# Layer 0 of a flamingo decoder on one core: norms, router, slots and scatter in one block, with the cross attentions' keys and values beside both

**Profiler page.** One profiled execution on the slowest core, in us unless ns is written; L12 is line 12 of the kernel. 1 busy time (PEld: TensorE's weight loads), 2 busy tenths in 40 slices (PEclk: granted clock), 3 DMA queues, 4 the chain that ended last, 5 costly groups with the idle time before them and its releaser, 6 DMA issues. The chain is left out here.

```text
span 3607.1 us, 60298 instructions
## 1 busy us (share of the span) xinstructions
PE 2863.9 (79%) x20178; PEld 1832.5 (51%) x20178; DVE 2156.6 (60%) x4946; ACT 1479.3 (41%) x3032; POOL 1108.7 (31%) x1494
## 2 busy tenths in 40 slices
PE   5488886376899994689947798999889649999993
PEld 4233334132455553433323585444468648888882
DVE  7699994677677775634478687888777610000003
ACT  5377773254223224589835453222245211111120
POOL 3211110377233335412298442000044431111110
PEclk7599996699899997589969899999989669999996
DMA  7866643499422223678300441000054221112204
GB/s 258 208 115 120 119 105 140 150 365 354 144 79 82 79 81 136 163 139 134 61 1 1 158 145 30 1 1 1 1 160 133 95 61 56 47 53 75 64 29 140
DMA packets 261417, 386.10 MB, mean 107 GB/s; under 512 B 56673, under 2 KB 188750, under 8 KB 260864
## 3 DMA queue, kind: packets, MB, share of 16 engines
q1 hardware_dynamic: 230288, 305.68, 31.8%
q0 software_dynamic: 25152, 68.22, 5.4%
q10 hardware_dynamic: 5680, 8.39, 0.7%
HBM read 227.49 MB, written 160.24 MB: 107 GB/s over the span
## 5 line engine op out<-in xcount | busy, mean ns | idle before, releaser
L3172 POOL DMA_INDIRECT rows_out<-e_out,e_tr_dest x224 | 234.8, 1048 | 866.8 <-DVE e_out L3822 507.8
L3822 DVE COPY e_out<-e_psD 128x512 f32<-128x512 f32 x40 | 27.6, 691 | 495.3 <-PE e_psD L3790 495.1
L1243 ACT ACTIVATE a_pt<-a_psS 128x512 f32<-128x512 f32 x512 | 277.6, 595 | 105.1 <-PE a_psS L1139 100.8
L3584 PE MATMUL e_psG<-e_wgu,e_yT 128*128 x576 | 275.9, 602 | 28.9 <-ACT e_yT L3616 26.3
L1265 DVE TENSOR_REDUCE a_mx_sb<-a_psM 128x4 f32<-128x1024 f32 x256 | 292.9, 1213 | 9.2 <-PE a_psM L1122 8.3
L3790 PE MATMUL e_psD<-e_w,e_hT 128*128 128x256 f32 x1280 | 293.0, 389 | 0.0
L1153 PE MATMUL a_psV<-a_pt,a_vt 128*18 128x256 f32 x4096 | 290.2, 386 | 1.2 <-issue 0.8
L3779 PE MATMUL e_psH<-e_yT,e_w 128*128 128x256 f32 x1280 | 284.6, 381 | 1.6 <-issue 0.8
L3722 ACT ACTIVATE e_hT<-e_psH 128x512 f32<-128x512 f32 x160 | 95.5, 597 | 455.3 <-PE e_psH L3779 455.3
L3790 PEld LDWEIGHTS e_psD<-e_w,e_hT 128*128 128x128 f32 x1280 | 247.8, 196 | 34.1
L3779 PEld LDWEIGHTS e_psH<-e_yT,e_w 128*128 128x128 f32 x1280 | 244.2, 191 | 35.6 <-issue 2.1
(11 more groups left out here) (433 smaller groups left out, 6197.7 us busy)
## 6 DMA issues: line engine op xcount, KB each, us to landing
kbd<-e_wd SPq DMA_DIRECT2D x64, 512.0 KB, 3.9
cr_kbd<-kbd SPq DMA_DIRECT2D x64, 512.0 KB, 3.4
rows_in<-zeros POOLq DMA_DIRECT2D x36, 522.0 KB, 6.6
e_xin<-rows_in SPq DMA_DIRECT2D x144, 128.0 KB
vbd<-e_bd SPq DMA_DIRECT2D x64, 272.0 KB, 3.6
cr_vbd<-vbd SPq DMA_DIRECT2D x64, 272.0 KB, 2.7
cq_rows<-rows_out SPq DMA_DIRECT2D x32, 512.0 KB, 5.9
e_w<-in_L_ffn_w_dram SPq DMA_DIRECT2D x16, 1024.0 KB, 7.6
```

The costliest lines, as they stand in the source:

```text
L1243: act.activation(pt[:, probs(t, h), b, :, :], psS[:, unit(t, h, b) % S_BANKS, :].rearrange("p (k c) -> p k c", k=KC), ACT.Exp, scale=scale ...
L3172: pool.indirect_dma_start(out=self.rows_out[0:limit, :], out_offset=bass.IndirectOffsetOnAxis(ap=self.dest[:, t:t + 1], axis=0), in_=rows, ...
L3584: ins = pe.matmul(psG[:, u, :], yT[:, u, k, :], wgu[:, e, k, :], start=(k == 0), stop=(k == KC - 1))
```

**Starting point.**

- median of three runs: 3624.02 us
- time of the profiled execution: 3608.83 us
- its span: 3607.1 us
- DVE busy, share of the span: 2156.6 us, 60%
- POOL busy, share of the span: 1108.7 us, 31%
- PE busy, share of the span: 2863.9 us, 79%
- DMA, slices 9 and 10 of 40 (about 721 to 902 us): 9 tenths or more, 365 and 354 GB/s
- norms, from first to last instruction: 570.2 to 588.6 us
- router and slots, first scattered row: 589 to 674.3 us
- scatter with keys and values, until the experts' first instruction on GpSimd: 674.3 to 905.7 us

**Computes.**

```python
def _layernorm(x, axis=-1, eps=1e-05):
    m = jnp.mean(x, axis=axis, keepdims=True)
    v = jnp.var(x, axis=axis, keepdims=True)
    return (x - m) / jnp.sqrt(v + eps)

# layer 0, feed-forward, on 4096 tokens of 256
logits = x @ router_weight.T + router_bias          # 16 experts
top_val, top_idx = jax.lax.top_k(logits, TOP_K)     # 4 of them
top_val = jax.nn.softmax(top_val, axis=-1)
...
# layers 2 and 3, cross attention
k_img = rms_norm(ctx_img @ Wk_img + bk_img, gk_img).reshape(b, -1, n, d)
v_img = (ctx_img @ Wv_img + bv_img).reshape(b, -1, n, d)
```

**Patch.** The four phases become one block, `phase_route0`. The norm's statistics are taken in four groups of eight tiles, two of them ahead of the router and two within it. The top-8 values and indices are taken per tile inside the router's loop, two and three tiles behind. Seven of the 32 steps of keys and values run in the router's loop, after tiles 4, 8, ..., 28; the other 25 are spread over the 32 tiles of the scatter. The table of tile numbers to experts (`passed`, `tile_no`, `expert_of`) is computed after the first tile's rows are prepared. The experts' weights are loaded two per step beside the router, and their bias (broadcast to 128 partitions) after the slots, as its room holds the slots' scratch tiles before.

```diff
-                phase_norms(core, "n1")
                 with ExitStack() as c2:
-                    logits = core.sb(c2, "logits0", [P, TILES, 16], F32)
-                    phase_project(core, "l0", 16, logits, weight_rows=a["L0_ffn_router_weight"], bias=a["L0_ffn_router_bias"],
-                                  prefetch=experts.load_up)
-                    phase_slots(core, "s0", 16, 4, logits, weight, slot, f_gate(0), expert_of=expert_of)
-                with ExitStack() as c2:
                     experts.hold_bias(c2)
                     with ExitStack() as c3:
-                        pairs = KeysValues(core, c3, "kv", *experts.rooms(), ctxT, key_weights, kbd, vbd)
-                        phase_scatter(core, "sc0", 4, slot, rows_in, D0, MARK0, None, pairs)
+                        keys = KeysValues(core, c3, "kv", *experts.rooms(), ctxT, key_weights, kbd, vbd)
+                        phase_route0(core, a["L0_ffn_router_weight"], a["L0_ffn_router_bias"], weight, slot, expert_of, f_gate(0),
+                                     rows_in, experts, keys)

+    BESIDE = [4 * j + 4 for j in range(7)]
+    STEPS = keys.ITEMS // 2
+    LATER = {(j - len(BESIDE)) * T // (STEPS - len(BESIDE)): j for j in range(len(BESIDE), STEPS)}
+    BEHIND = 2
...
+            @block.sync
+                sp.dma_start(w[0:E, :], w_rows).then_inc(w_loaded, 16)
+                sp.dma_start(b[:, :], ...).then_inc(bias_loaded, 16)
+                keys.sync_start(sp)
+                experts.load_up(sp, range(2))
+                for j in range(len(BESIDE)):
+                    keys.sync(sp, j)
+                    experts.load_up(sp, range(2 + 2 * j, 4 + 2 * j))
+                for j in range(len(BESIDE), STEPS):
+                    keys.sync(sp, j)
+                    if j == len(BESIDE):
+                        sp.wait_ge(slotted, 1)
+                        experts.load_up_bias(sp)
+                keys.sync_end(sp)
...
+            @block.tensor
+                for t in range(T + 1):
+                    if t < T:
+                        turn(t)
+                    if t >= 1:
+                        project(t - 1)
+                    if t in BESIDE:
+                        keys.tensor(pe, BESIDE.index(t))
...
+            @block.vector
+                survey(0)
+                survey(1)
...
+                for t in range(T + BEHIND + 2):
+                    if t < T:
+                        if t % G == 0:
+                            dve.wait_ge(powed, t // G + 1)
+                        if t % G == 4 and t // G + 2 < NG:
+                            survey(t // G + 2)
+                        if t >= 2:
+                            dve.wait_ge(y_turned, t - 1)
+                        dve.tensor_scalar(yn[:, t % 2, :], ...).then_inc(y_ready, 1)
+                    a = t - BEHIND
+                    if 0 <= a < T:
+                        dve.wait_ge(projected, a + 1)
+                        dve.tensor_tensor(logits[:, a, :], psR[:, a % 2, 0:E], b[:, :], ALU.add).then_inc(taken, 1)
+                    a -= 1
+                    if 0 <= a < T:
+                        dve.max(top[:, a, :], logits[:, a, :]).then_inc(tops, 1)
+                    a -= 1
+                    if 0 <= a < T:
+                        dve.max_index(idx[:, a, :], top[:, a, :], logits[:, a, :]).then_inc(indices, 1)
+                    if t in BESIDE:
+                        if t == BESIDE[0]:
+                            keys.vector_setup(dve)
+                        keys.vector_front(dve, BESIDE.index(t))
+                        keys.vector_back(dve, BESIDE.index(t))
...
+                prepare(0)
+                c.link(dve.tensor_tensor(passed, ...))
+                c.link(dve.tensor_reduce(tile_no, passed, AX_X, ALU.add))
+                c.link(dve.tensor_scalar(expert_of[:, :], tile_no, E - 1.0, None, ALU.min))
+                dve.sem_inc(slotted, 1)
+                for t in range(T):
+                    if t in LATER:
+                        keys.vector_front(dve, LATER[t])
+                    if t + 1 < T:
+                        prepare(t + 1)
+                    if t in LATER:
+                        keys.vector_back(dve, LATER[t])
+                keys.vector_end(dve)
```

More of the change, by code:

```diff
@@ L440, in zero_rows @@
     return issue
[L443 to L465, removed]
@@ L469, in phase_project @@
[L469 to L581, removed]
@@ L1423, in sync_start, with store_keys, sync @@
             self.load(sp, i)
[L1425 to L1431, removed]
+    def store_keys(self, sp, i):
+        u = i % 2
+        sp.wait_ge(self.keys_laid, i + 1)
+        sp.dma_start(self.kbd_dram[i // TILES][i % TILES], self.kbd[:, u, :]).then_inc(self.k_stored[u], 16)
+    def sync(self, sp, step):
+        for i in (2 * step, 2 * step + 1):
             u = i % 2
@@ L1437, in sync, with sync_end @@
             if i >= 2:
-                store_keys(i - 2)
-        store_keys(self.ITEMS - 2)
-        store_keys(self.ITEMS - 1)
+                self.store_keys(sp, i - 2)
+    def sync_end(self, sp):
+        self.store_keys(sp, self.ITEMS - 2)
+        self.store_keys(sp, self.ITEMS - 1)
         for u in range(2):
@@ L1467, in gpsimd @@
             pool.tensor_tensor(self.rms[:, i:i + 1], self.base[:, i:i + 1], self.core.half[:, 0:1], ALU.pow).then_inc(self.powed, 1)
-    def tensor(self, pe):
-        def project(i):
-            layer, u = i // TILES, i % 2
-            pe.wait_ge(self.loaded[i % 4], 16 * (i // 4 + 1))
-            if i >= 2:
-                pe.wait_ge(self.biased, i - 1)
-            for k in range(KC):
-                ins = pe.matmul(self.psK[:, u, :], self.ct[:, i % 4, k, :], self.w[:, layer, k, :], start=(k == 0), stop=(k == KC - 1))
-            ins.then_inc(self.projected, 1)
-        def turn(i):
-            u = i % 2
-            pe.wait_ge(self.normed, i + 1)
-            if i >= 2:
-                pe.wait_ge(self.keys_laid, i - 1)
-            for k in range(KC):
-                ins = pe.transpose(self.psT[:, u, k * P:(k + 1) * P], self.kn[:, u, k * P:(k + 1) * P], self.core.ident[:, :])
-            ins.then_inc(self.turned, 1)
-        pe.wait_ge(self.w_loaded, 16 * 12)
-        for i in range(0, self.ITEMS, 2):
-            project(i)
-            project(i + 1)
-            if i:
-                turn(i - 2)
-                turn(i - 1)
-        turn(self.ITEMS - 2)
-        turn(self.ITEMS - 1)
@@ L1498, in scalar, with project, turn @@
-    def scalar(self, act):
+    def project(self, pe, i):
+        layer, u = i // TILES, i % 2
+        pe.wait_ge(self.loaded[i % 4], 16 * (i // 4 + 1))
+        if i >= 2:
+            pe.wait_ge(self.biased, i - 1)
+        for k in range(KC):
+            ins = pe.matmul(self.psK[:, u, :], self.ct[:, i % 4, k, :], self.w[:, layer, k, :], start=(k == 0), stop=(k == KC - 1))
+        ins.then_inc(self.projected, 1)
+    def turn(self, pe, i):
+        u = i % 2
+        pe.wait_ge(self.normed, i + 1)
+        if i >= 2:
+            pe.wait_ge(self.keys_laid, i - 1)
+        for k in range(KC):
+            ins = pe.transpose(self.psT[:, u, k * P:(k + 1) * P], self.kn[:, u, k * P:(k + 1) * P], self.core.ident[:, :])
+        ins.then_inc(self.turned, 1)
@@ L1499, in square, with tensor, tensor_end, scalar @@
+    def tensor(self, pe, step):
+        if step == 0:
+            pe.wait_ge(self.w_loaded, 16 * 12)
+        self.project(pe, 2 * step)
+        self.project(pe, 2 * step + 1)
+        if step:
+            self.turn(pe, 2 * step - 2)
+            self.turn(pe, 2 * step - 1)
+    def tensor_end(self, pe):
+        self.turn(pe, self.ITEMS - 2)
+        self.turn(pe, self.ITEMS - 1)
+    def scalar(self, act, step):
         def square(i):
@@ L1503, in square @@
             act.activation(self.junk, self.kv[:, i % 4, 0:DIM], ACT.Square, accum_out=self.square[:, i:i + 1]).then_inc(self.squared, 1)
-        act.wait_ge(self.made, 10)
-        for i in range(self.ITEMS):
+        if step == 0:
+            act.wait_ge(self.made, 10)
+        for i in (2 * step, 2 * step + 1):
             u = i % 2
@@ L2659, in _, with phase_route0 @@
                         residual(s - 1)
-def phase_slots(core, name, E, K, lg_all, weight, slot, gate, capacity=None, expert_of=None):
+def phase_route0(core, w_rows, w_bias, weight, slot, expert_of, gate, rows_in, experts, keys):
     nc = core.nc
-    T = TILES
-    all_experts = capacity is not None
-    chain, found, exped, posed, ioted, tops, indices = (
-        core.sem(name + k) for k in ("_ch", "_fd", "_ex", "_ps", "_io", "_tp", "_ix"))
+    n = "r0_"
+    T, E, K, G = TILES, 16, 4, 8
+    NG = T // G
+    BESIDE = [4 * j + 4 for j in range(7)]
+    STEPS = keys.ITEMS // 2
+    LATER = {(j - len(BESIDE)) * T // (STEPS - len(BESIDE)): j for j in range(len(BESIDE), STEPS)}
+    BEHIND = 2
+    LIMIT, MARK = D0, MARK0
+    W = TAGS + 1 + K
```

(191 more changed lines are left out.)

132 lines of the change are left out of this document (48 added, 84 removed).

**Estimate beforehand.** In the scatter, GpSimd (6.4 us per tile) and the DMA engines (87% busy) were taken to run close together. First row 19 us later, scatter 23 us shorter: about -5 us, so 3618 us, range 3596 to 3640.

**Outcome.** The kernel now needs 0.89% more time.

| | before | after |
|---|---|---|
| median of the timed runs | 3618.50 us (4 runs, 3612.55 to 3624.63) | 3648.37 us (4 runs, 3643.07 to 3659.76) |
| ratio, 95% interval | | 1.0089 [1.0072, 1.0105] |
| profiled execution, its span | 3608.83, 3607.1 us | 3643.07, 3640.2 us |
| block's first statistics | 570.2 us | 574.3 us |
| from there to the first scattered row | 104.0 us | 140.1 us |

The change makes the kernel slower by 0.9%. The two spans differ by 33.1 us: 4.1 lie ahead of the block, in an attention that is the same in both, 36.1 ahead of the first scattered row, -8.7 in the scatter, 1.7 behind it.

The account below looks back on a forecast made before the run.

Parts of the forecast that it names:

- the first scattered row 19 us later: Ahead of the scatter: two savings of 15 us against 49 us for seven router steps and half of the statistics.
- the scatter 23 us shorter: Scatter: from 231 to about 208 us, as the weights' wait and seven steps' roots on GpSimd go.
- Merging the blocks: Ahead of the first scattered row: first normalized tile 15 us earlier, slots' chain 15 us less, half of the statistics in the loop.
- 5 us of VectorE work each and about 2 us of waiting for TensorE's projections, 49 us: Router's loop: cost of the seven steps of keys and values given to it, on the same in-order engines.
- The prediction's way to the slower side: Router: 10 us a step, not 7, as transposes, copies and layings wait in turn; about 3640 us; slower by over 0.5%: 0.20.
- The term of the roots: Scatter: seven steps' roots leave GpSimd, 9 us; 25 times 1.3 us of roots are left.
- The wait for the weights of keys and values: Scatter: 15 us of its 231 us are this wait, which goes.
- some 12 us of waits: Scatter: added with the tail to 196 us of GpSimd work, about 208 us; the 4.2 MB bias shares the stores' queue.

**Why the prediction was wrong.**

It said 3618 us, no change, from two terms that nearly cancel: the first scattered row 19 us later, the scatter 23 us shorter. The kernel took 3648.37 us, a ratio of 1.0089 [1.0072, 1.0105]. The main cause is the seven steps of keys and values in the router's loop. With them taken out again, and the rest of the change kept, the kernel took 3590.93 us, 0.9937 [0.9918, 0.9956] of the kernel before: the merging is a gain of 0.6%, and the seven steps turn it into a loss of 0.9%. A second cause is the load of the experts' bias, moved into the scatter: 12.7 us.

- **Merging the blocks: right.** The first normalized tile was to come 15 us sooner, the slots' chain to be 15 us shorter, and half of the statistics to go into the loop, which the sum put at nothing. Without steps, first statistics to first scattered row fell from 104.0 to 75.8 us: 28 us, of which the first tile brought 15.0 and the shorter chain 16.6, while the loop, with its statistics and top values, took 3.4 more.
- **"5 us of VectorE work each and about 2 us of waiting for TensorE's projections, 49 us": the step that failed first.** The seven steps cost 64.3 us, the difference of that time with them (140.1 us) and without (75.8 us): 9.2 each. VectorE's own 5 us was right (4.6 us in a typical step). It then waited for projections 38.5 us in all, 4.05 + 1.02 us in a typical step, not 2, and TensorE waited 2.4 us behind each later step for the router's next tile. The 2 us stood on no row: in the scatter before, VectorE waited 25.1 us for the projections of 32 steps, 0.8 each; TensorE projects there at a granted clock of 0.93 to 0.97, with only the transposes of the steps between. In the router the eight matmul records of a step took 5.0 to 6.2 us instead of 3.6, and began only behind the tile's own matmuls. The prediction's way to the slower side, 10 us for a step in place of 7, with 3640 us, had nearly this price, and that engines wait for each other in turn; but it named transposes, copies and layings, where the long wait was for the projections, and gave it the smaller chance.
- **It is not a matter of one misplaced wait.** With the projections issued one and two tiles ahead, VectorE no longer waited 4.05 us for them, but 4.0 us for the router's logits, which now stood behind them in TensorE's queue; the period of four tiles and a step went from 13.9 to 13.55 us and the first row came 8 us sooner. With half of the projections left out it came 9.6 us sooner. So both engines' work is on the path: VectorE's timeline of a typical step is 5.1 us of waiting and 4.6 us of work, one behind the other. How much of the 5.1 us is TensorE's low clock and how much the handovers between the engines stays open.
- **"The scatter: 23 us less": the step that failed second.** It fell by 8.7 us. The term of the roots nearly held: seven steps fewer were to bring 9 us on GpSimd, and putting the seven steps back into the scatter cost 7.2 us. The wait for the weights of keys and values was put at 15 us; GpSimd stood idle 11.1 us for it, and that wait went. The term that failed is "some 12 us of waits" and the tail: GpSimd waited 23.0 us for VectorE before its roots and 4.8 us at the end, 27.8 us. The bias of the experts, 4.2 MB, which the change moves from the router into the scatter, makes most of the miss. The prediction named it inside the 12 us; alone it is 12.7 us, as the scatter fell from 222.7 to 210.0 us with only a sixteenth of it loaded. The load went from a stretch with a DMA share of 0.76 (the router before) to one at 0.99 (the 18 us behind its issue).
- **The reckoning** of the two spans, 33 us: 36.1 ahead of the first row (28 gained by merging, 64 paid for steps), -8.7 in the scatter, 1.7 behind, and 4.1 in an attention ahead of the block that the change doesn't touch. The forecast was +19 and -23.

The granted clock bears on the first miss. In the router's loop it was 0.50 of full speed, the level of 1.2 GHz, without steps, and 0.71 on average with them. The Trainium skill, "TensorE: Matmul & The Clock Gate", section "Part 1: The HAM clock gate (the "warmup" mystery)", says that the clock is at half rate by default and that activity releases it. The trace agrees: with the projections issued ahead, TensorE idled 2.61 us, the four projection records shortly behind that ran at a granted clock of 0.50 in 3.76 us, and the next four, after TensorE had worked on almost without a break, at 0.99 in 1.99 us.

**What to carry to other kernels.**

Work put "beside" a pipeline of engines that each work in the order of their program is hidden only if the pipeline leaves those engines idle at the right time. Here VectorE and TensorE were the router's own, and each step was paid with both engines' shares in turn (9.2 us), while the stage that it left was paced by another engine (GpSimd's indirect DMAs, 5.2 us for each tile) and gave back 1 us. So price a moved step twice, by what the receiving loop's period becomes and by what the giving loop's pacing engine loses. And when a block is merged, follow every load that changes its place: here 4.2 MB, put where the DMA engines were already full, cost 12.7 us, a little over their 11.5 us at the scatter's 365 GB/s.

**What the runs showed of the hardware.**

- Half of the matmul work saved much less than half of its time: in a typical step of the router's loop four records of projections took 3.76 us at a granted clock of 0.50 (the level of 1.2 GHz), and all eight 5.16 us, as the clock was at 1.00 (2.4 GHz) at their end. The mean clock of the loop was 0.57 and 0.71.
- A DMA share of 0.88 over a long stretch was no sign that the DMA engines set its pace: seven more steps (13 MB) raised it to 1.01 in the middle of the scatter and added 7 us. Yet 4.2 MB in a single load added 12.7 us, in a short stretch where the share was 0.99 at 371 GB/s: rows that the pipeline, two tiles deep, was waiting for landed with it. The Trainium skill, "DMA: Bandwidth & Descriptors", section "Queues, rings and completion order", says that each DMA engine takes turns between the queues that have work. VectorE's wait of 7.38 us for rows of GpSimd's queue, while SyncE's queue held the bias, doesn't contradict that, but no run here separates it from plain lack of bandwidth.
- A stage that no edit touches differed by 6 to 10 us between profiles: layer 1's part took 612.5 and 612.3 us in the profiles before and after, and 618.6 to 621.9 in those of the five experiments. The cause stays open. A smaller effect than that is to be read in its own stage, not in the span.
